# Longer loop bodies on TensorE, and a pair-by-pair release at the change of image groups

### Which function is being tuned?

```python
x = _L0_conv_ref(x, ...)            # window attention + MLP ("attention stage")

def step(u, _):                     # "surface stage", 10 times
    ux, uy, uxx, uxy, uyy = _derivs(u)          # 3x3 and 5x5 stencils, clipped
    g2 = ux * ux + uy * uy
    denK = jnp.maximum(1.0 + g2, EPS)
    K = jnp.clip((uxx * uyy - uxy * uxy) / (denK * denK + EPS), -5.0, 5.0)
    denH = jnp.sqrt(1.0 + g2 + EPS)
    H = ((1.0 + uy*uy) * uxx - 2.0*ux*uy*uxy + (1.0 + ux*ux) * uyy) / (2.0 * denH**3 + EPS)
    H = jnp.clip(H, -5.0, 5.0)
    u = u + DT * jnp.clip(alpha * K + beta * H, -1.0, 1.0)
    u = jnp.pad(u[:, :, 1:-1, 1:-1], ((0, 0), (0, 0), (1, 1), (1, 1)), mode='edge')
    return (u, None)
u, _ = jax.lax.scan(step, x, None, length=10)
x = 0.7 * u + 0.3 * x
x = _L2_conv_ref(x, ...)            # conv, relu, conv, residual
x = _L3_conv_ref(x, ...)
```

### What does the change do?

The attention loop of TensorE turns over 20 slots in place of 4; the slots that fill no whole turn follow it unrolled. The surface loop of TensorE turns over 85 units in place of 17, with the first 85 units unrolled ahead of it. At a change of groups, and at the start, SyncE counts `unit_ready` up by four as each pair has landed (and by one for the rest unit), in place of once after two pairs and the rest unit and once after all.

```diff
-        def every_slot(eng, slot):
+        def every_slot(eng, slot, turns=1):
+            last = 9 + (CHUNKS - 12) // (4 * turns) * (4 * turns)
             for i in range(-2, 9):
                 slot(i, i % 4)
-            with eng.Fori(9, CHUNKS - 3, 4) as i:
-                for k in range(4):
+            with eng.Fori(9, last, 4 * turns) as i:
+                for k in range(4 * turns):
                     slot(i + k, (1 + k) % 4)
-            for i in range(CHUNKS - 3, CHUNKS + 3):
+            for i in range(last, CHUNKS + 3):
                 slot(i, i % 4)
...
-            every_slot(pe, slot)
+            every_slot(pe, slot, 5)
...
-            load_pair(0, 0)
-            landed(16 * loads_pair)
-            sp.sem_inc(unit_ready, KT)
-            for j in range(1, FIRST):
+            c = 0
+            for j in range(HI):
+                if j == FIRST:
+                    load_rests(0)
+                    c += 16 * rests
+                    landed(c)
+                    sp.sem_inc(unit_ready, 1)
                 load_pair(0, j)
-            load_rests(0)
-            for j in range(FIRST, HI):
-                load_pair(0, j)
-            n0 = 16 * (loads_pair * HI + rests)
-            sp.wait_ge(moved, n0)
-            sp.sem_inc(unit_ready, UNITS - KT)
+                c += 16 * loads_pair
+                landed(c)
+                sp.sem_inc(unit_ready, KT)
+            n0 = c
...
                             load_rests(g + 1)
                             c = c + 16 * rests
                             landed(c)
-                            sp.sem_inc(unit_ready, STEP_A)
+                            sp.sem_inc(unit_ready, 1)
...
                         load_pair(g + 1, j)
                         c = c + 16 * loads_pair
                         landed(c)
-                if load:
-                    sp.sem_inc(unit_ready, UNITS - STEP_A)
+                        sp.sem_inc(unit_ready, KT)
...
-            with pe.Fori(UNITS, TOTAL, UNITS) as n:
-                for k in range(UNITS):
-                    unit(n + k, k, False)
+            for k in range(UNITS, 5 * UNITS):
+                unit(k, k % UNITS, False)
+            with pe.Fori(5 * UNITS, TOTAL, 5 * UNITS) as n:
+                for k in range(5 * UNITS):
+                    unit(n + k, k % UNITS, False)
```

### What did one profiled run look like?

One profiled execution on the slowest core, in us unless ns is written; L12 is line 12 of the kernel. 1 busy time (PEld: TensorE's weight loads), 2 busy tenths in 40 slices (PEclk: granted clock), 3 DMA queues, 4 the chain that ended last, 5 costly groups with the idle time before them and its releaser, 6 DMA issues. The chain is left out here.

```text
span 32062.8 us, 711581 instructions
## 1 busy us (share of the span) xinstructions
PE 29580.6 (92%) x268504; PEld 13607.4 (42%) x268504; DVE 25143.7 (78%) x27502; ACT 24522.8 (76%) x26129; POOL 9712.9 (30%) x9868
## 2 busy tenths in 40 slices
PE   8888888999989989998998999899899889989999
PEld 5555555543333433443333344344344334433333
DVE  7777777789979988997997999799799889952102
ACT  7777777789979988997997999799799889941010
POOL 0000000034434434443443444344344444421000
PEclk9999999999999999999999999999999999999999
DMA  1111111189989999998999999899899999999757
GB/s 28 26 26 26 25 26 26 25 154 175 175 165 175 175 170 171 175 176 164 174 176 169 171 176 176 163 175 175 164 175 175 174 166 175 176 274 326 227 186 246
DMA packets 2326266, 4890.58 MB, mean 153 GB/s; under 512 B 632624, under 2 KB 764720, under 8 KB 2322608
## 3 DMA queue, kind: packets, MB, share of 16 engines
q0 software_dynamic: 1224320, 3655.97, 63.8%
q1 hardware_dynamic: 945328, 923.48, 10.7%
q10 hardware_dynamic: 154112, 270.62, 2.3%
HBM read 746.01 MB, written 497.03 MB: 39 GB/s over the span
## 5 line engine op out<-in xcount | busy, mean ns | idle before, releaser
L879 PE MATMUL surf_ps<-surf_u,surf_matf 64*64 64x512 f32 x184960 | 20206.0, 595 | 1608.5 <-ACT surf_Cc L926 503.2
L879 PEld LDWEIGHTS surf_ps<-surf_u,surf_matf 64*64 64x64 f32 x184960 | 8439.8, 134 | 13375.5 <-issue 13242.7
L983 POOL DMA_DIRECT2D surf_u<-surf_ds x4080 | 3478.3, 1163 | 3694.7 <-DVE surf_ds L1046 3332.7
L967 POOL DMA_DIRECT2D surf_p2q<-surf_p2q x1360 | 1984.5, 1459 | 7496.4 <-DVE surf_Hc L1062 7476.3
L1187 PE MATMUL conv_ps<-conv_rows,conv_w 128*96 128x512 f32 x8256 | 3556.0, 593 | 165.6 <-DVE conv_rows L1208 113.2
L1053 DVE SCALAR_TENSOR_TENSOR surf_rH<-surf_Hc,surf_dt_ab,surf_rH 128x1024 f32<-128x1024 f32 x1360 | 1746.6, 1284 | 1964.1 <-ACT surf_rH L909 1597.0
L961 POOL DMA_DIRECT2D surf_Hc<-surf_m x1360 | 1707.8, 1256 | 3457.1 <-DMA surf_Hc<-surf_Ha 2951.5
L934 ACT ACTIVATE surf_p2q<-surf_pq 128x2048 f32<-128x2048 f32 x1360 | 2592.3, 1906 | 152.5 <-DVE surf_pq L1018 148.5
L976 POOL DMA_DIRECT2D surf_nK<-surf_B x1360 | 1333.8, 981 | 4236.0 <-ACT surf_B L938 4039.7
L971 POOL DMA_DIRECT2D surf_Hc<-surf_Ha x1360 | 2408.2, 1771 | 0.9 <-DMA surf_nK<-surf_B 0.9
L1187 PEld LDWEIGHTS conv_ps<-conv_rows,conv_w 128*96 128x96 f32 x8256 | 1344.9, 163 | 2376.8 <-issue 2367.3
(11 more groups left out here) (92 smaller groups left out, 43227.6 us busy)
## 6 DMA issues: line engine op xcount, KB each, us to landing
surf_p2q<-surf_p2q POOLq DMA_DIRECT2D x1360, 512.0 KB, 10.6
surf_Hc<-surf_Ha POOLq DMA_DIRECT2D x1360, 512.0 KB, 12.3
surf_nK<-surf_B POOLq DMA_DIRECT2D x1360, 512.0 KB, 11.6
surf_Hc<-surf_m POOLq DMA_DIRECT2D x1360, 512.0 KB, 9.0
surf_u<-surf_ds POOLq DMA_DIRECT2D x1360, 256.0 KB, 5.3
surf_u<-surf_ds POOLq DMA_DIRECT2D x2720, 128.0 KB, 7.6
conv_rows<-hidden SPq DMA_DIRECT2D x688, 256.0 KB, 3.9
hidden<-conv_outs ACTq DMA_DIRECT2D x688, 192.0 KB, 4.5
```

The lines of the kernel that those rows point to most:

```text
L879: mm = pe.matmul(ps[out, t, :], matf[rows, mat, :], u[rows, k, t, off + 2:off + 2 + W], start=(i == 0), stop=(i == len(taps) - 1))
L967: pool.dma_start(buf("p2", par), buf("q2", par), accum_op=ALU.add).then_inc(g_sum, 16)
L983: pool.dma_start(u[rows, k, t, 2:W + 2].rearrange("p a w -> p (a w)"), ds[found, t, :], accum_op=ALU.add).then_inc(u_added, 16)
```

### How fast was the old version?

| | |
|---|---|
| time, median of 3 runs (lowest to highest) | 32072.46 us (32072.08 to 32109.36) |
| the profiled execution: its own time, its span | 32064.44 us, 32062.8 us |
| granted TensorE clock over the span | 0.965 |
| busy share of the span: PE, VectorE, ScalarE, GpSimd | 92%, 78%, 76%, 30% |
| surface matmuls: busy, one matmul | 20206.0 us, 595 ns |
| DMA busy share, 6600 to 8600 us (inside a group) | 0.98 |
| DMA busy share, 8600 to 10600 us (with one change of groups) | 0.94 |
| PE busy in the same two stretches | 1941.53 us, 1809.37 us |

### Faster or slower?

Change in run time: -2.8%.

| | before | after |
|---|---|---|
| time, median | 32076.55 us | 31202.44 us (4 runs, 31175.31 to 31207.34) |
| ratio, 95% interval | | 0.9724 [0.9707, 0.9740] |
| the profiled execution, span | 32062.8 us | 31173.6 us |
| granted TensorE clock over the span | 0.965 | 0.982 |
| first and last start of a surface matmul | 6540.1, 28333.0 us | 6063.5, 27449.3 us |

The kernel is 874 us faster. By the first and the last surface matmul, the profiled spans split the gain in three: 476.6 us up to the start of the surface stage, 407.1 us in it (21792.9 to 21385.8 us), and 5.5 us behind it.

What follows compares the result with a forecast made beforehand. The prediction took PE as busiest in the attention stage and the adding DMAs as setting the pace in the surface stage. Gains of 185 + 55 + 280 = 520 us gave 31550 us, range 31330 to 31790.

Steps and rivals of the forecast that it cites:

- the third term: Surface loop of TensorE: 79 turns become 15, 218 us at most, of which a quarter, 55 us, was counted.
- Turns of the attention loop: TensorE's attention loop: 49 fewer turns at 4.7 us idle free up to 231 us; 185 us after a fifth returns as waits.
- The change of groups: Seven changes of groups: last pair lands unchanged, four units remain in place of eight; 59 us each, cut to 40, 280 us.
- this discount: At a change of groups: 59 us lowered to 40 us because the chain stretches with the adding DMAs running through it.
- Turns of the surface loop: TensorE's surface loop: 64 fewer turns at 3.4 us, 218 us at most; adding DMAs set the pace, so 55 us.
- the quarter that was to come through: Surface loop: of at most 218 us of stalls removed, a quarter, 55 us, was counted as gain.
- The strongest way to the other side: Long bodies stall as often, chain of four pairs stretches 80 us against 59 saved: 32220 us; chance of slower 0.02.

### Why was the prediction wrong?

The forecast was 520 us of gain, and 874 us came. The gain has two causes: with the longer attention loop alone the kernel got 502 us faster, and with the pair-by-pair release alone 422 us; with the longer surface loop alone it got 48 us slower. So the direction was right, the sizes of two terms were too small, and the third term was not there at all.

**Turns of the attention loop: 185 us forecast, 502 us measured with this part alone.** This is the step that failed most, and the main cause of the miss. The forecast priced a turn by TensorE's idle time, 4.7 us, and took a fifth off for waits that might return, as VectorE and ScalarE were put at 77% busy (in this stage they were 73%). But a turn of this loop cost 9.4 us: a slot that holds a turn took 32.57 us against 23.14. About 4.9 us of it are two gaps without an instruction. The rest is busy time: behind the gaps of one such turn (3681 to 3694 us in the trace before) the granted clock was 0.50, that is 1.2 GHz in place of 2.4, and the same 32 matmuls took 3.79 us in place of 2.05. Over the stage that shows as 255 us less PE busy time for the same matmuls when the loop alone was lengthened. Hardly any waits came back: TensorE's other large waits in the stage rose by 15 us, with VectorE and ScalarE 79% busy. The Trainium skill describes this pattern (TensorE: Matmul & The Clock Gate, "HAM oscillation — how this bites in real kernels"): a wait in every iteration of a loop sends the array back to its low clock, so that the next work starts slow each time. The traces agree, with a turn of the loop in place of the DMA wait that the Trainium skill tells of: the granted clock was 0.94 over the stage before and 0.99 with the longer loop alone.

**The change of groups: 280 us forecast, 422 us measured alone (59 us a change in the stage).** The forecast let the last pair of images land at the same moment as before, with four units behind it in place of eight, which is 59 us a change, and brought that down to 40 us for a chain of stores and loads that stretches under the adding DMAs. The step that failed is this discount: the chain took 405 to 410 us before and at most 391 to 402 after, although in the first change TensorE did 317 us of work during it in place of 263 and the DMA share over it rose from 0.84 to 0.93. The stretch did come in the first three pairs (the third was there 341 to 345 us into the chain, 314 to 321 before), but the last pair made up for it, with at most 50 to 57 us in place of 87 to 92; why it got faster was not tried. The path was also not quite the one forecast. Not the last pair but the third ended TensorE's last wait at a change, and the last one landed during the 59 us that TensorE works on the third. So the same eight units as before began some 64 us earlier, of which 59 us were seen. That the 59 us first worked out came true is in part luck. TensorE's waits for SyncE fell from 119 to 48 us a change.

**Turns of the surface loop: 55 us forecast, 48 us slower measured alone (1.0014, interval 1.0005 to 1.0024).** That most of it would not be seen was argued rightly: the adding DMAs set the pace inside a group. It is now shown: with half of the columns left out of the four large adds, a unit took 14.68 us in place of 15.27, TensorE's waits for ScalarE vanished, and TensorE ran 17 units without a wait. This does not tell apart the load on the DMA engines and the time that one add takes. The step that failed is the quarter that was to come through. With whole DMAs every microsecond of stall that went (225 us) came back as a wait for ScalarE (269 us more), which itself waited longer for a sum by DMA (887.6 to 1314.0 us). With halved DMAs the lengthened loop gained 108 us by the medians, 75 us by the stage. Why the long loop costs a little with whole DMAs is open.

HBM traffic does not show this limit: the page of the profile has 39 GB/s over the span, since the adds run between SBUF buffers, while the 16 DMA engines are busy 98 to 99% of the time inside a group. The Trainium skill says to judge DMA by HBM utilization and not by occupancy, and then to find the DMA resource that binds (Perfetto Trace Analysis, "Identifying the Most-Contended Engine"). Here HBM traffic and occupancy differ, and the gain from the halved adds (1676 us) agrees with occupancy.

**The strongest way to the other side** (stalls as frequent as before, and a chain longer by a fifth) did not happen: 11 slots with a turn are left of 60, and the chain is at most 402 us long, where it was 405 to 410.

### What carries over to other kernels?

Price a regular stall of TensorE by the distance between equal points of two iterations, not by its idle time: the slow matmuls behind the stall are booked as busy. In this kernel a stall cost time only where TensorE set the pace; where its waits for others are longer in sum than the stalls and another resource is full, shorter stalls come back as waits. Units of a serial chain of stores and loads should be released one by one. To price that, look for the link that the consumer will wait for last: it need not be the last link.

### What did the runs show of the hardware?

- The cost of a loop turn on TensorE differed widely. In the attention stage, with a DMA share of 0.15 over the stage, it was two gaps of about 2.4 us and, at the turn near 3680 us, 13 us behind them at the lower clock (0.50); in the surface stage one gap of 3.4 us with a DMA share of 0.98, and 1.1 us with a DMA share of 0.65. Within the unrolled bodies (20 slots, 85 units) there were hardly any issue waits: 22 and 14 pieces were left in the whole stages. Why the two loops differ was not tried.
- An add of one SBUF buffer to another by DMA took 9.0 to 12.3 us to land at 512 KB and 3.5 to 6.1 us at 256 KB (medians of the four large adds of a unit). With the four at 512 KB and the rest of the traffic, the DMA share inside a group was 0.98 to 0.99 at 175 GB/s; with the four at 256 KB it was 0.65 at 111 GB/s.
